# A selective scan whose last group's states are halved by GpSimd before TensorE sums them

## The edit

Once VectorE has weighed the last group of a block (g = 3), GpSimd adds the tile's second half (two states) to its first half, in place, and TensorE sums only two blocks of that tile in place of four. GpSimd does this after the input that it makes in the same slot, and ahead of its side tasks. TensorE puts the sum of the last group behind the side tasks of that slot.

```diff
@@ class Batches
-                if itself if ahead < SLOTS else following:
+                due = itself if ahead < SLOTS else following
+                last_group = name_of == "pe" and slot % G == G - 1
+                if due and not last_group:
                     main(now if ahead < SLOTS else after, ahead % SLOTS // G, ahead % G)
+                if name_of == "pool" and slot % G == G - 1 and itself:
+                    self.fold(now, slot // G)
                 for name, n in TASKS[name_of][slot]:
...
                     if there:
                         tasks[name](batch, n % DC if name in ("y", "dt") else n)
+                if due and last_group:
+                    main(now, slot // G, G - 1)
@@ gpsimd
+        def fold(t, j):
+
+            b, _ = t
+            pool.wait_ge(weighed, b * (DC * G) + (j * G + G))
+            pool.sem_inc(pace, 1)
+            X.tensor_tensor(state[:, G - 1, 0:GL // 2], state[:, G - 1, 0:GL // 2], state[:, G - 1, GL // 2:], ALU.add)\
+                .then_inc(folded, 1)
@@ tensor
-            pe.wait_ge(weighed, q + 1)
-            for n in range(GN):
+            if g < G - 1:
+                pe.wait_ge(weighed, q + 1)
+            else:
+                pe.wait_ge(folded, b * DC + j + 1)
+            for n in range(GN if g < G - 1 else GN // 2):
                 last = T_.matmul(y_bank[j % 2][:, 0:L], ident[:], state[:, g, n * L:(n + 1) * L],
-                                 start=(g == 0 and n == 0), stop=(g == G - 1 and n == GN - 1))
+                                 start=(g == 0 and n == 0), stop=(g == G - 1 and n == GN // 2 - 1))
             last.then_inc(summed, 1)
```

More of the change, by code:

```diff
@@ L901, in selective_scan @@
     decay_ready, input_ready = sem("decay_ready"), sem("input_ready")
-    scanned, weighed, summed = sem("scanned"), sem("weighed"), sem("summed")
+    scanned, weighed, summed, folded = sem("scanned"), sem("weighed"), sem("summed"), sem("folded")
     y_skip, y_ready = sem("y_skip"), sem("y_ready")
@@ L1150, in out @@
             X.tensor_tensor(out_rstd[:], out_var_eps[:], minus_half[:, 0:1], ALU.pow).then_inc(rstd_out, 1)
-        return Batches("pool", pool, main, {
+        def fold(t, j):
[4 more added lines that the diff above has]
+                .then_inc(folded, 1)
+        run = Batches("pool", pool, main, {
             "norm": norm, "norm_apply": spread_taps, "dt": make_dt, "y": gate_y, "out": out})
+        run.fold = fold
+        return run
     def scalar(act):
```

## The computation

```python
def step(h, inp):
    x_t, dt_t, B_t, C_t = inp
    dA = jnp.exp(dt_t[..., None] * A)
    dBx = dt_t[..., None] * B_t[:, None, :] * x_t[..., None]
    h = dA * h + dBx                       # (sequence, 1024 channels, 16 states)
    y = jnp.einsum('bdn,bn->bd', h, C_t)   # sum over the 16 states
    return (h, y)
...
y = (ys + D_param[None, :, None] * xc) * jax.nn.silu(z)
return jnp.einsum('bdl,hd->blh', y, out_proj_w)
```

## Baseline

| | whole span | 1200 to 1300 us, in the scan stage |
|---|---|---|
| TensorE matmul busy | 1663.4 us (91%) | 97.00 of 100 us |
| VectorE busy | 1496.9 us (82%) | 92.94 of 100 us |
| ScalarE busy | 967.6 us (53%) | 71.30 of 100 us |
| GpSimd busy | 890.6 us (49%) | 73.82 of 100 us |
| granted TensorE clock, share of full | 0.97 | 1.00 |

### Its profile

The page is one execution under the profiler, slowest core; times in us unless marked ns, Lnnn a source line. Parts: engine busy times, 40 slices in busy tenths (PEclk is TensorE's granted clock), DMA queues, the critical chain, the costliest instruction groups (busy, mean ns, idle before and its releaser), DMA issues. The chain is left out here.

```text
span 1821.8 us, 21447 instructions
## 1 busy us (share of the span) xinstructions
PE 1663.4 (91%) x6226; PEld 1108.7 (61%) x6226; DVE 1496.9 (82%) x2229; ACT 967.6 (53%) x1986; POOL 890.6 (49%) x692
## 2 busy tenths in 40 slices
PE   8999999999999789999999999999899999674896
PEld 3445454444446468677777687687687677442742
DVE  4778888778874499999998998998998999994545
ACT  3234333333333378677776686785776776551300
POOL 1111211211130377777777777777677777781111
PEclk9999999999999899999999999999999999997989
DMA  8001001000010300301202102103003003003101
GB/s 314 24 12 35 18 19 35 18 18 17 24 34 7 139 29 1 117 1 49 80 1 94 36 1 94 35 1 129 1 1 128 1 1 116 1 1 108 57 29 64
DMA packets 40004, 85.96 MB, mean 47 GB/s; under 512 B 8336, under 2 KB 9616, under 8 KB 39888
## 3 DMA queue, kind: packets, MB, share of 16 engines
q1 hardware_dynamic: 39888, 84.60, 13.3%
HBM read 71.75 MB, written 12.85 MB: 46 GB/s over the span
## 5 line engine op out<-in xcount | busy, mean ns | idle before, releaser
L1104 POOL TENSOR_TENSOR c_state<-c_dtx,c_B_all 128x1024 f32<-128x1024 f32 x256 | 601.7, 2355 | 129.6 <-PE c_y L1381 127.4
L1294 DVE TENSOR_TENSOR_SCAN c_decay<-c_decay,c_state 128x1024 f32<-128x1024 f32 x256 | 586.3, 2290 | 26.0 <-DVE c_x_res L1359 6.0
L1381 PE MATMUL c_y<-c_state,c_ident 128*128 128x256 f32 x2048 | 497.8, 387 | 55.9 <-DVE c_state L1296 54.5
L1177 ACT ACTIVATE c_decay<-c_dt,c_A_neg 128x256 f32<-128x256 f32 x1024 | 426.7, 464 | 215.3 <-DVE c_state L1296 206.9
L1381 PEld LDWEIGHTS c_y<-c_state,c_ident 128*128 128x128 f32 x2048 | 390.0, 193 | 148.1 <-DVE c_state L1296 63.5
L1296 DVE TENSOR_TENSOR c_state<-c_decay,c_C_all 128x1024 f32<-128x1024 f32 x256 | 313.4, 1224 | 8.8
L1413 PE MATMUL c_front<-c_xnT,c_in_proj 128*128 128x256 f32 x992 | 240.8, 388 | 3.8 <-ACT c_z L1236 2.9
L1413 PEld LDWEIGHTS c_front<-c_xnT,c_in_proj 128*128 128x128 f32 x992 | 185.3, 191 | 47.4 <-issue 15.8
L690 PE MATMUL a_down_bank<-a_w_down,a_actT 128*128 128x512 f32 x352 | 161.6, 608 | 4.5 <-ACT a_actT L601 4.5
L648 PE MATMUL a_mm<-a_w_gate,a_xnT 128*128 128x512 f32 (+1 forms) x384 | 153.4, 556 | 2.4 <-ACT a_xnT L548 1.4
L648 PE MATMUL a_mm<-a_w_up,a_xnT 128*128 128x512 f32 (+1 forms) x384 | 155.1, 554 | 0.0
(11 more groups left out here) (250 smaller groups left out, 1845.6 us busy)
## 6 DMA issues: line engine op xcount, KB each, us to landing
c_B_all<-bc_rows SPq DMA_DIRECT2D x32, 512.0 KB, 7.6
c_C_all<-bc_rows SPq DMA_DIRECT2D x32, 512.0 KB, 8.7
a_x_in<-x SPq DMA_DIRECT2D x16, 256.0 KB, 2.7
c_in_proj<-in_proj SPq DMA_DIRECT2D x2, 2048.0 KB, 16.3
a_x_res<-x SPq DMA_DIRECT2D x16, 256.0 KB, 2.6
x_after_router<-a_x_out SPq DMA_DIRECT2D x16, 256.0 KB, 2.1
c_x_in<-x_after_router SPq DMA_DIRECT2D x8, 512.0 KB, 3.9
c_x_res<-x_after_router SPq DMA_DIRECT2D x8, 512.0 KB, 3.7
```

What stands on the lines that cost most here:

```text
L1104: X.tensor_tensor(state[:, g, :].rearrange("p (n l) -> p n l", n=GN), a, B_all[:, parity, g * GN:(g + 1) * GN, :], ALU.mult).then_inc(inpu ...
L1177: last = A.activation(decay[g % 2][:, n, :], dt[:, j % 2, :], ACT.Exp, scale=A_neg[:, j, g * GN + n:g * GN + n + 1])
L1294: V.tensor_tensor_scan(hidden, hidden, state[:, g, :], 0.0, ALU.mult, ALU.add).then_inc(scanned, 1)
L1381: last = T_.matmul(y_bank[j % 2][:, 0:L], ident[:], state[:, g, n * L:(n + 1) * L], start=(g == 0 and n == 0), stop=(g == G - 1 and n == G ...
```

## Expected

The prediction took VectorE to bound the scan stage, its one large wait coming from TensorE's backlog. It summed 1821.7 - 18 = about 1804 us, range 1796 to 1819 us.

## Timing with the edit

Slower: a run takes 2.1% more time than it did.

The changed kernel took 1860.9 us (median of 4 runs, 1855.8 to 1865.8) where the kernel before took 1822.1: a ratio of 1.021, with a 95% interval of 1.0195 to 1.0227. It is 39 us slower.

The account below looks back on a forecast made before the run.

Parts of the forecast that it names:

- VectorE bounds the scan stage.: Scan stage: the end waits for VectorE, with 3.5 us of work in about 3.8 us per slot, almost never lacking an input.
- So most of the seven waits should go: 18 us of 20.9.: VectorE's waits for the next batch's root mean square, 3.0 us each, come from TensorE's backlog; 18 us should go.
- 1.89 us for eight matmuls: TensorE's sums in every fourth slot: half of 1.89 us saved, 0.95 us in each of 64 blocks, 60 us in all.
- While TensorE does its side task the add is mostly hidden.: GpSimd's 64 new adds, 1.27 us each, 81 us in all, mostly hidden during TensorE's side task.
- VectorE should not feel it.: Last group's buffer comes free about 1 us later; slot 24's input has 3.2 us to spare, so VectorE is unaffected.
- The rival that it named: GpSimd's inputs exceed the slack; VectorE waits 0.5 us in 64 blocks, 32 us: 1836 us; chance of slower 0.08.

## Looking back

### Why the prediction was wrong

The prediction was 1804 us, 18 us faster; measured were 1860.9 us, 39 us slower (interval of the ratio 1.0195 to 1.0227).

**The main cause.** In each middle batch VectorE computes the shift of the output norm, a tiny operation on one element in each partition, from a root that GpSimd makes. Before, it took 154 ns and fell into a pause of GpSimd between the root and its next input. In the changed kernel the root comes late, and GpSimd goes on to its next input without a pause, so the tiny operation stands until that input has ended: at one such place VectorE waited 1.14 us for the root and the operation then took 2.17 us. In the six middle batches, which are 21.5 us longer than before, the operation grew from 1.7 to 12.9 us and its wait from 1.3 to 7.9. With that operation moved to ScalarE, the changed kernel took 1832.7 us, 27 of the 39 us less, and its six middle batches took 771.9 us against 772.5 before; by an estimate from its rows, the kernel before would gain about 9 us from the same edit, so some 18 of these 27 us are what the change had made of that operation.

**What makes the root late.** TensorE's sum of the last group was put behind its side task, so that group's buffer comes back to GpSimd late, and GpSimd works in order: it refills that buffer, then makes the root, then its next input. This order alone, with four blocks summed and no add at all, made the kernel 26 us slower (1849.3 us), with the same scene in its trace: GpSimd waited 1.62 us for the late sum and VectorE 1.86 us for the root. In the changed kernel the new add stands ahead of the refill too, and the two delays overlap. The long operation itself needs neither: with the old order, two blocks summed and no add, it took 10.7 us in the middle batches, as GpSimd no longer waited for TensorE behind the root. There the root was not late, and VectorE's wait for the root mean square had shrunk by about as much, so that kernel was 7.4 us faster all the same. The changed kernel has the long operation without that gain.

**VectorE bounds the scan stage.** This held in the middle batches: in the changed kernel with the small operation moved, TensorE stood 41.7 us there for the add, and yet they were as long as before.

**"So most of the seven waits should go: 18 us of 20.9."** This step failed twice. The prediction subtracted TensorE's saved matmuls from its backlog and took the backlog as gone. Where that saving was given alone (two of the four blocks summed, nothing waited for), TensorE's lateness at slot 20 fell from 3.6 to 1.8 us, the wait fell only from 20.9 to 11.5 us, and the kernel gained 7.4 us, less than half of the 18. The saving was also put too high: 1.89 us for eight matmuls counts an overlap with what follows, which begins 1.72 us behind their start, and the sums' busy time fell by 44 us and not 60. In the changed kernel the wait stayed at 20.9 us: TensorE was still 3.3 us late at slot 20, since in the six middle batches it had stood 41.7 us for the add, nearly the 46 us that the prediction had it save there.

**"While TensorE does its side task the add is mostly hidden."** The add's size was right (1267 ns, estimated at 1.27 us) and its work is cheap: with nobody waiting for it the kernel took 1819.7 us, 4 us more than without it. What was missed is where it stands. It is in GpSimd's ordered queue behind `dt`, which waits for ScalarE's softplus, which waits for TensorE, and behind an input; and TensorE waits for it. That is a ring of three engines, and its cost when it isn't hidden was shown with the sum put back ahead of the side task: 1970.9 us, 148 us slower. With the side task ahead, TensorE's waits for the add fell from 160.8 to 82.8 us, but that same order, by itself, costs 26 us.

**"VectorE should not feel it."** The prediction checked the input of slot 24 and its 3.2 us to spare, and late inputs have no row in the list of VectorE's waits. It did not follow what else stands behind the refill in GpSimd's queue, and it put the cost of the new order at nothing. The rival that it named, inputs that come late, is not what happened.

**The last batch.** It took 12.3 us more in the trace. There the add holds up the sum that VectorE's skip needs (5.2 us of waits, none before). With the add left out there, the batch took 6.9 us less, with a granted clock of 0.96 in place of 0.85; with the small operation moved and the add kept, it took 6.4 us less at 0.87. Both differences are near what one trace can resolve. How much the lower clock cost is open: with the saving alone the clock was 0.89 in that stretch and it took 151.3 us, 1.2 over before. With the add left out the batch was still 5.4 us over before, and the order alone cost 3.6 there (153.7 us against 150.1).

**What is not settled.** At slot 29 of the changed kernel the late sum, and what stands behind the add ahead of the refill, end within about 0.1 us of each other, and no run kept the add and the new order while giving the buffer back early, so how much of the root's lateness is due to which is open. That the 41.7 us of waits keep TensorE as late as before is argued from sums, not isolated. The traces hold 32 of the 39 us.

### What to carry to other kernels

When an engine's work is moved back in its order, list what waits for its end, and then all that stands behind those waits in the other engines' ordered queues; a tiny operation there can cost more than the work that was saved. Work moved to an engine with idle time is cheap only as long as nobody waits for it: the same add cost 4 us without a waiter and up to 148 us with one. A tiny operation can also owe its short time to a pause of another engine, and work that is saved may close that pause. And busy time saved on an engine that is late but does not bound the stage is worth at most the waits that its lateness causes; here it was about half of them.

### What the runs showed of the hardware

- A VectorE operation on one element in each partition with both tensor inputs in SBUF took about 154 ns, and up to 2170 ns in the changed kernel (2349 with the sum put back ahead of the side task) where a GpSimd `tensor_tensor` had begun just before it: it ends when GpSimd's does (1281.50 and 1281.49 us in the changed kernel, 1281.43 and 1281.41 with the order alone). The scan (2286 to 2299 ns) and the weighing (1223 to 1225 ns), with one input in PSUM, never got longer in the changed kernel beside the same GpSimd operations. The Trainium skill, "SBUF — State Buffer", section "Who interferes with whom", says that a VectorE instruction with two SBUF inputs contends with a GpSimd instruction that reads SBUF, and the page's "Summary: rules for kernel authors" that the second one to issue is blocked until the first finishes. By that rule, the traces agree.
- A `tensor_scalar` on two elements in each partition, with one tensor input, met the same: in the kernel before it took 2.34 us from 1276.83, beside a GpSimd input from 1276.80 to 1279.15, and 0.17 us in four of the six middle batches.
- TensorE's granted clock was 0.85 of full over the last batch of the changed kernel, where it stood 44 us in all and up to 6.8 us at a time, and 0.98 before, with 35 us in pieces of at most 2.9. With the saving alone it was 0.89, with 32 us in pieces of at most 3.8. The matmuls of the sum took 379 ns in the median and up to 795, as the two levels of 2.4 and 1.2 GHz would have it; single ones of 792 ns are in the kernel before too.
- GpSimd's float32 `tensor_tensor` took 727 ns for 256 columns, 1267 for 512 and 2357 for 1024.
